# Attention: the row maxima on contiguous blocks of 128 queries in place of every fourth query

## The edit

A maximum takes 128 queries that lie side by side as its weights, where it took every fourth of the 512. VectorE's turned block is written contiguously, where its columns were interleaved by four. The maxima go to memory in four transfers, one for each block of 32 partitions and only the four partitions of it that carry heads, in pieces of 32 values, where one transfer took all 128 partitions in pieces of 128 values. They come back in two transfers for a group, one for each half of the rows, each a row of 512 values for both heads, where four transfers were made. The counts that are waited for follow.

```diff
             def keep_maxima(u, g):
                 sp.wait_ge(nz_made, u * NG + g + 1)
                 if positive(u * NG + g - 1):
-                    sp.wait_ge(nm_in, 64 * (u * NG + g - 1))
-                sp.dma_start(scratch["maxima"][g % 2].rearrange("t p n -> p t n"),
-                             nsplit[:, g % 2].bitcast(F32)).then_inc(nm_out, 16)
+                    sp.wait_ge(nm_in, 32 * (u * NG + g - 1))
+                kept = scratch["maxima"][g % 2].rearrange("w (t q b r) -> b w (t q) r", t=2, q=QT, b=4)
+                for quarter in range(4):
+                    sp.dma_start(kept[quarter],
+                                 nsplit[32 * quarter:32 * quarter + 4, g % 2].bitcast(F32)
+                                 .rearrange("w t (q r) -> w (t q) r", q=QT)).then_inc(nm_out, 16)
 
             def load_maxima(u, par, g):
-                sp.wait_ge(nm_out, 16 * (u * NG + g + 1))
+                sp.wait_ge(nm_out, 64 * (u * NG + g + 1))
                 if positive(u * NG + g):
-                    sp.wait_ge(nm_in, 64 * (u * NG + g))
-                src = scratch["maxima"][g % 2].rearrange("t (b z h i) n -> z h i t b n", b=4, z=8,
-                                                              h=2, i=2)[0]
+                    sp.wait_ge(nm_in, 32 * (u * NG + g))
+                src = scratch["maxima"][g % 2].rearrange("(h i) (t n) -> h t i n", h=2, t=2)
                 for half in range(2):
                     row = BLOCK * half + MAX_ROW
-                    for i in range(2):
-                        sp.dma_start(qst[row:row + 2, par, 2 * g + i, :]
-                                     .rearrange("p (b n) -> p b n", b=4).bitcast(F32),
-                                     src[half, i]).then_inc(nm_in, 16)
+                    sp.dma_start(qst[row:row + 2, par, 2 * g:2 * g + 2, :].bitcast(F32),
+                                 src[half]).then_inc(nm_in, 16)
...
                     if count > 1:
-                        pool.wait_ge(nm_out, 16 * (count - 1))
+                        pool.wait_ge(nm_out, 64 * (count - 1))
...
-                dve.transpose(nzt[:, g % 2, :].rearrange("p (r q) -> p q r", q=QT),
+                dve.transpose(nzt[:, g % 2, :].rearrange("p (q r) -> p q r", q=QT),
                               nz[:, g % 2].rearrange("p (q w) -> p q w", q=QT)) \
                     .then_inc(nz_turned, 1)
...
                 block = slice(BLOCK * half, BLOCK * half + MAX_ROWS)
-                queries = qst[block, u % 2, pair, :].rearrange("p (n q) -> p q n", q=QT)
-                pe.matmul(ps[:, max_bank(u, m)], queries[:, qt], kst[block, u % 2, pair, :],
+                pe.matmul(ps[:, max_bank(u, m)], qst[block, u % 2, pair, qt * P:(qt + 1) * P],
+                          kst[block, u % 2, pair, :],
                           start=True, stop=True).then_inc(max_mm, 1)
...
                     if block % 2 == 0:
-                        pe.wait_ge(nm_in, 64 * (u * NG + block // 2 + 1))
+                        pe.wait_ge(nm_in, 32 * (u * NG + block // 2 + 1))
...
-        maxima = nc.dram_tensor("maxima", [2, 2, P, QT * 32], F32).ap()
+        maxima = nc.dram_tensor("maxima", [2, G, 2 * S], F32).ap()
```

## What the kernel has to compute

```python
def _mha(x, ctx, mask, qw, qb, kw, kb, vw, vb):
    q = _split_heads(x @ qw + qb)          # 16 heads of 16
    k = _split_heads(ctx @ kw + kb)
    v = _split_heads(ctx @ vw + vb)
    scores = jnp.einsum('bqhd,bkhd->bhqk', q, k) / np.sqrt(D // H)
    if mask is not None:
        scores = scores + mask
    probs = jax.nn.softmax(scores, axis=-1)
    out = jnp.einsum('bhqk,bkhd->bqhd', probs, v)
    return out.reshape(x.shape[0], x.shape[1], D)
```

## Where the time went without the edit

| What | Before |
|---|---|
| median of 3 runs | 1839.58 us (1839.55 to 1842.9) |
| the profiled execution | 1842.71 us, span 1840.8 us |
| granted TensorE clock, mean of the span | 0.966 |
| TensorE matmul busy over the span | 1712.5 us (93%) |
| TensorE weight loads, which overlap matmuls | 1302.3 us (71%) |
| VectorE busy | 1440.4 us (78%) |
| ScalarE busy | 1207.6 us (66%) |
| GpSimd busy | 1170.7 us (64%) |
| scores' matmuls idle until the maxima's rows have been loaded | 2.5 us |
| writes of the maxima to memory: from issue to landing, median | 4.7 us |

### Profiler output for the unedited kernel

The page is one execution under the profiler, slowest core; times in us unless marked ns, Lnnn a source line. Parts: engine busy times, 40 slices in busy tenths (PEclk is TensorE's granted clock), DMA queues, the critical chain, the costliest instruction groups (busy, mean ns, idle before and its releaser), DMA issues. The chain is left out here.

```text
span 1840.8 us, 35103 instructions
## 1 busy us (share of the span) xinstructions
PE 1712.5 (93%) x11784; PEld 1302.3 (71%) x11784; DVE 1440.4 (78%) x2810; ACT 1207.6 (66%) x2256; POOL 1170.7 (64%) x1062
## 2 busy tenths in 40 slices
PE   3999999999999999999988889838999999999996
PEld 2555655556555656555547888838999999999996
DVE  4888888888888888888836898976777777877874
ACT  2377777777777777777765445416777777777773
POOL 5357556575556755456457466665778768777776
PEclk8699999999999999999999999968999999999998
DMA  6656665556565566555517566646777767777772
GB/s 169 133 114 135 134 138 132 125 118 141 133 137 121 126 128 127 132 131 115 130 42 260 211 237 222 249 138 209 226 226 233 234 217 227 238 217 227 228 234 52
DMA packets 132904, 310.38 MB, mean 169 GB/s; under 512 B 16858, under 2 KB 55386, under 8 KB 132468
## 3 DMA queue, kind: packets, MB, share of 16 engines
q1 hardware_dynamic: 117844, 287.31, 54.9%
q0 software_dynamic: 13440, 17.93, 4.9%
q10 hardware_dynamic: 1440, 2.89, 0.6%
HBM read 198.46 MB, written 109.35 MB: 167 GB/s over the span
## 5 line engine op out<-in xcount | busy, mean ns | idle before, releaser
L798 DVE TENSOR_REDUCE nz<-ps 128x1 f32<-128x512 f32 x1024 | 642.9, 683 | 132.6 <-PE ps L983 128.6
L739 ACT ACTIVATE spare<-ps 128x512 f32<-128x512 f32 x1024 | 542.4, 602 | 146.0 <-PE ps L993 144.8
L2017 POOL TENSOR_TENSOR kq<-slices_f,kq 128x256 fp32r<-128x256 f32 x224 | 302.8, 1451 | 117.7 <-ACT kq L2075 106.7
L983 PE MATMUL ps<-kq 50*128 50x512 f32 x1024 | 330.4, 481 | 10.1 <-DMA kq<-parts_kept 9.4
L993 PEld LDWEIGHTS ps<-kq 52*128 52x128 f32 x1024 | 128.8, 187 | 246.0 <-ACT spare L739 123.2
L993 PE MATMUL ps<-kq 52*128 52x512 f32 x1024 | 295.4, 462 | 3.7 <-DMA kq<-maxima 2.5
L1005 PE MATMUL ps<-spare,vaug 128*32 128x512 f32 x2048 | 273.8, 607 | 0.0
L983 PEld LDWEIGHTS ps<-kq 50*128 50x128 f32 x1024 | 230.9, 307 | 33.9 <-DVE nz L798 18.0
L1929 DVE TENSOR_TENSOR slices_f<-ps_f,slices_f 128x256 f32<-128x256 f32 x224 | 94.0, 420 | 118.8 <-ACT slices_f L2067 101.9
L2174 PE MATMUL ps_f<-kq 128*128 128x256 f32 x896 | 179.7, 284 | 5.9 <-DVE kq L1893 5.9
L2008 POOL DMA_INDIRECT out<-x_tok,targets x72 | 139.6, 1939 | 38.2 <-DMA out<-x_tok,targets 25.8
(11 more groups left out here) (258 smaller groups left out, 4028.3 us busy)
## 6 DMA issues: line engine op xcount, KB each, us to landing
we_raw<-in_experts_w SPq DMA_DIRECT2D x120, 896.0 KB, 4.9
kq<-parts_kept SPq DMA_DIRECT2D x384, 128.0 KB, 4.6
xs<-zeros SPq DMA_DIRECT2D x64, 518.0 KB, 7.5
parts_kept<-parts SPq DMA_DIRECT2D x64, 512.0 KB, 3.1
x_raw<-xs SPq DMA_DIRECT2D x32, 259.0 KB, 2.9
maxima<-nsplit SPq DMA_DIRECT2D x64, 128.0 KB, 4.7
x<-sum_tok SPq DMA_DIRECT2D x16, 512.0 KB, 2.9
x_tok<-x SPq DMA_DIRECT2D x16, 512.0 KB, 4.9
```

The source lines that it names most:

```text
L739: act.activation(probs[:, e % 8], ps[:, bank_of[e, u][0]], ACT.Exp, scale=SCALE).then_inc(exp_made, 1)
L798: dve.tensor_reduce(nz[:, g % 2, place:place + 1], ps[:, max_bank(u, m)], AX.X, ALU.max, negate=True).then_inc(max_made, 1)
L983: pe.matmul(ps[:, max_bank(u, m)], queries[:, qt], kst[block, u % 2, pair, :], start=True, stop=True).then_inc(max_mm, 1)
L2017: pool.tensor_tensor(u_lo[:, it], u_f[:, pq % UPS], u_hi[:, it].bitcast(F32), ALU.subtract).then_inc(ulo_made, 1)
```

## Measured

Run time went down by 1.0%.

| | Before | After |
|---|---|---|
| median | 1841.12 us (4 runs) | 1824.16 us (4 runs, 1822.83 to 1826.82) |
| ratio to before | 1 | 0.9899, 95% interval 0.9885 to 0.9913 |
| span of the profiled execution | 1840.8 us | 1822.6 us |
| TensorE weight loads, busy | 1302.3 us | 1230.7 us |
| last exponential of the attention starts at | 954.8 us | 936.2 us |

The kernel is about 17 us faster, 1.0%, and all of it lies in the attention: its last exponential comes 18.6 us earlier in the trace and the span is 18.2 us shorter. The forecast was 58 us.

The account below looks back on a forecast made before the run. TensorE sets the attention's pace, VectorE some 8 us behind per period. Saving 120 ns for each of 32 pairs in 16 periods gives 61 us; less a few for VectorE waits, 58 us: 1782 us, range 1750 to 1816.

Parts of the forecast that it names:

- That the stride makes the load long: Attention, the maxima's weight loads on TensorE: the stride is the whole difference, so contiguous loads fall from 307 to 187 ns.
- that 120 ns count once for each of four pairs of maxima in a block: Attention on TensorE: paired maxima load side by side, so 120 ns saved per pair, 3.8 us a period, 61 us in all.
- VectorE's part: Attention: VectorE reduces at 683 ns a bank over three banks, so TensorE sometimes waits; a few microseconds off the gain.
- That the transfers lie off the path: Transfers of the maxima's rows in the attention: they do not set the pace; TensorE waits only 2.5 us in all.
- The way to the other side: Attention: stride not the cause, late rows cost TensorE half a microsecond at each of 64 groups, 1872 us; slower had chance 0.07.

## Afterwards

### Why the prediction had the sign right and the size wrong

The main cause of the measured outcome: the contiguous weight loads are 120 ns shorter, and most of that was hidden behind streaming or given back to VectorE, so that it shortened a block of the attention (an eighth of a period) by 0.135 us, 17 us over 128 blocks, where 0.48 us, 61 us, had been counted.

- **That the stride makes the load long: right.** The maxima's load took 307 ns with every fourth query as weights and 185 ns with contiguous ones. With this one thing changed in the kernel before, the load took 186 ns and the kernel 11.6 us less (7.6 to 15.7). With the strided loads put back into the changed kernel, they took 307 ns again and 2.4 us of the gain were left (0.6 to 4.2).
- **The step that failed: that 120 ns count once for each of four pairs of maxima in a block.** The prediction knew that loads overlap the streaming ahead of them, yet counted the two loads of every pair as one exposed load. The traces show per place what a load costs; a stretch is taken from its first load to the first load of what follows.
  - In the last stretch of a block (two scores, two maxima, values) the two scores stream while the maxima load: 0.676 us before and 0.677 us after, a gain of nothing.
  - In the first (two scores, two maxima, score, maximum) the gain was 0.099 us, and it lies behind the last maximum's load: that load starts within 60 ns of the end of a VectorE reduction in 106 of 108 stretches before and in 111 of 111 after, and from there to the next work's load the time fell from 0.548 to 0.440 us. With VectorE's reductions cut to half the keys no such load waits, and the first stretch takes nearly the same with strided loads as with contiguous ones, 0.917 and 0.901 us.
  - In the second (score, maximum, two scores, two maxima) the last load waits in the same way and the time behind it fell by 0.12 us, but it also starts 0.083 us later, so 0.037 us were left. With VectorE out of the way it is the first maximum of this stretch that counts, as nothing streams ahead of it: 1.033 us with strided loads, 0.904 us with contiguous ones.
  - That this is a matter of place was shown, in the changed kernel with strided loads and the cut reductions, by putting the two scores first: with loads of 308 ns the stretch fell from 1.028 to 0.901 us, and the time by 7.8 us to that of contiguous loads.
- **VectorE's part: named, far too small.** The forecast took off 3 us for TensorE waiting for VectorE in some blocks. The wait stood in nearly every block already before the change: the loads' idle time that VectorE ended, 18.0 us from 40 to 930 us, hid it, as the long loads filled most of it (49.8 us with the short ones). Between the last load of the first stretch and that of the second lie three reductions, and this time stayed at 2.2 us, so a gain ahead of the second wait is for the most part lost in it. VectorE had 8 us of a 56 us period to spare in the mean, and that mean hid that three banks carry no slack from one stretch to the next. But VectorE is not the main place where the forecast was lost: with it out of the way, the contiguous loads were worth only 7.3 us in the changed kernel (1803.49 against 1796.16 us, by medians taken on two chips), since a part of what they give in the second stretch is waited for again in the last (0.746 against 0.807 us), at a bank that ScalarE has to free.
- **That the transfers lie off the path: right at the old pace, not at a faster one.** The new transfers and transpose alone, with the strided loads put back, were worth 2.4 us. But with contiguous loads alone the three stretches gained as much as with the whole change, 0.133 against 0.135 us a block, and yet the kernel only 11.6 us (7.6 to 15.7): the matmuls' waits for the maxima's rows rose from 2.5 to 5.4 us, and the changed kernel has none. The two parts alone sum to 14.0 us, both together gave 18.6 us by the ratio (16.0 to 21.2); these waits are a likely reason, though the intervals alone could close the gap. With VectorE out of the way, the kernel with the old transfers and transpose took 1822.88 us and with the new ones, both with strided loads, 1803.49 us. The matmuls' waits for the rows make up some 10 of those 19 us (13.3 against 2.8 us, from 40 to 930 us); what the transpose and the slower clock (0.98 granted in the mean of 500 to 800 us with the old ones) have of the rest was not tried.
- **The way to the other side**, a load whose 307 ns don't come from the stride and rows that land late through four small transfers, did not come about in either half.

### What to carry to other kernels

A weight load's saving counted here only where nothing streams ahead of it or where it stands behind a wait; walk through the order of the products and count those places, not the loads. Where two waits for the same engine follow each other and that engine is busy between them, as VectorE with its three reductions, only what comes behind the last one counts. A change of order that puts products with a short load first can give what a faster load gives, as it did here with VectorE out of the way. And an engine's idle share in the mean is no slack where only three buffers stand between it and the engine that sets the pace.

### What the runs showed of the hardware

- A weight load of 50 x 128 values of 4 bytes took 307 ns with a step of 16 bytes and 185 ns contiguous. The Trainium skill's page "SBUF — State Buffer" (section "Door 1: The DMA port swizzle (why `[64,N]` ≈ `[32,N]`)") states that SBUF is read in lines of 16 bytes and that every access which crosses into a new line pays. With a step of 16 bytes each value lies in another line, and the trace agrees in kind: 122 ns more.
- Loads of 308 ns for the same halves of the array as products still streaming ahead of them cost no time at all: with VectorE's reductions cut and two scores put first, six products took 0.901 us, as with loads of 186 ns (0.904 us).
- A weight load that waited for VectorE to free a bank started 54 ns after the end of the reduction, in the median of the first stretches, before and after.
- VectorE's transpose of 128 x 128 values took 312 ns writing contiguously and 409 ns writing every fourth value; cutting its reductions from 512 to 256 values took them from 683 to 420 ns.
